# A four-layer graph network on one core: the constant added to copied rows by GpSimd in the weighing stage

## What was changed

All 22 adds of this block go from VectorE's program to a new program on GpSimd, which runs them one after another, each as soon as its chunk has landed. The loads, the stores, the three buffers and the semaphores stay as they are. In the dense pass the adds stay on VectorE; its calls only name the engine.

```diff
-    def add(self, dve):
+    def add(self, eng, engine):
...
-        dve.wait_ge(self.s_in[slot], 16 * (turn + 1))
-        self.nc.vector.tensor_tensor(rows, rows, self.m.base[:, :, :].to_broadcast([P, count, D]), ALU.add).then_inc(self.s_sum, 1)
+        eng.wait_ge(self.s_in[slot], 16 * (turn + 1))
+        engine.tensor_tensor(rows, rows, self.m.base[:, :, :].to_broadcast([P, count, D]), ALU.add).then_inc(self.s_sum, 1)
...
+    @block.gpsimd
+    def _(pool):
+        for _ in bulk.chunks:
+            bulk.add(pool, nc.gpsimd)
+
     @block.vector
     def _(dve):
         v = nc.vector
         steps = Steps(dve, s_step)
-        for _ in range(2):
-            bulk.add(dve)
         dve.wait_ge(s_score, 1)
...
                     dve.wait_ge(s_kept, g - 1)
-                for _ in range(per_group):
-                    bulk.add(dve)
                 join.pick(dve, g)
```

More of the change, by code:

```diff
@@ L1343, in _ @@
                 if (T - 1 - t) % BACK_STEPS == 0:
-                    bulk.add(dve)
+                    bulk.add(dve, v)
                 steps.link(v.scalar_tensor_tensor(m.rows[:, t - 1, :], m.rows[:, t, :], m.same[o][:, t:t + 1],
```

## The program it belongs to

```python
edge_index = jnp.stack([src, dst])
h = jnp.maximum(_layernorm(x, axis=-1), 0.0)
x = x + _L0_gnn_ref(h, src, dst, L0_gnn_W, L0_gnn_b, L0_gnn_gamma, L0_gnn_beta)
h = jnp.maximum(_layernorm(x, axis=-1), 0.0)
x = x + _L1_gnn_ref(h, src, dst, edge_weight, L1_gnn_Wk, ...)   # attention, softmax over the edges of a node
h = jnp.maximum(_layernorm(x, axis=-1), 0.0)
x = x + _L2_gnn_ref(h, src, dst, L2_gnn_kernel, L2_gnn_bias)
h = jnp.maximum(_layernorm(x, axis=-1), 0.0)
x = x + _L3_gnn_ref(h, edge_index, L3_gnn_W, L3_gnn_a, ...)
```

```python
w = e / s[dst]
h = jax.ops.segment_sum(w[..., None] * val, dst, num_segments=N)
```

## The kernel as it stood

| what | value |
|---|---|
| time, median of 3 runs | 3580.69 us (3577.72 to 3586.68) |
| the profiled execution's own time | 3577.5 us |
| its span in the profile | 3575.8 us |
| VectorE busy over the span | 2577.0 us (72%) |
| GpSimd busy over the span | 2149.2 us (60%) |
| adds of the constant row on VectorE, all 56 | 112.9 us, 2017 ns each |
| chunk load (896 KB), issue to landing, median | 4.9 us |
| chunk store (896 KB), issue to landing, median | 4.4 us |

### One profiled run, no edit

The page is one execution under the profiler, slowest core; times in us unless marked ns, Lnnn a source line. Parts: engine busy times, 40 slices in busy tenths (PEclk is TensorE's granted clock), DMA queues, the critical chain, the costliest instruction groups (busy, mean ns, idle before and its releaser), DMA issues. The chain is left out here.

```text
span 3575.8 us, 34242 instructions
## 1 busy us (share of the span) xinstructions
PE 1704.4 (48%) x7891; PEld 1169.4 (33%) x7891; DVE 2577.0 (72%) x7591; ACT 1107.9 (31%) x2159; POOL 2149.2 (60%) x1991
## 2 busy tenths in 40 slices
PE   0145001777000035666445344259946777775763
PEld 0033001555000035555422122036623444443653
DVE  6677787554787778888688888656638999994543
ACT  0000343222000035555322211034416777774000
POOL 6672775777687754444000177767737777760776
PEclk9998555888555557667656566555557888887555
DMA  8392442111677633333155122234434444440332
GB/s 349 107 385 58 109 106 71 40 39 40 210 273 277 232 119 103 104 115 110 57 215 195 35 87 86 71 112 149 142 81 123 106 107 121 106 107 17 93 97 72
DMA packets 169819, 449.44 MB, mean 126 GB/s; under 512 B 41712, under 2 KB 71925, under 8 KB 169698
## 3 DMA queue, kind: packets, MB, share of 16 engines
q1 hardware_dynamic: 90232, 246.47, 20.5%
q0 software_dynamic: 62720, 124.22, 14.0%
q10 hardware_dynamic: 16746, 77.48, 5.5%
HBM read 220.85 MB, written 231.72 MB: 127 GB/s over the span
## 5 line engine op out<-in xcount | busy, mean ns | idle before, releaser
L800 POOL DMA_INDIRECT out_x<-f_row,tail_idx x392 | 415.8, 1061 | 554.8 <-DVE f_row L1815 332.5
L792 POOL DMA_INDIRECT at_hg<-h_table,src_idx x196 | 219.5, 1120 | 246.9 <-ACT at_h L1518 185.9
L792 POOL DMA_INDIRECT dense_xd<-in_x,dst_idx x196 | 262.1, 1337 | 79.1 <-issue 60.9
L1552 PE MATMUL at_turned<-ident,at_h 128*128 128x128 f32 x392 | 96.9, 425 | 409.9 <-ACT at_h L1518 359.0
L2253 PE MATMUL kan_val<-kan_cube,w_kan 128*128 128x512 f32 (+1 forms) x672 | 276.3, 570 | 0.0
L800 POOL DMA_INDIRECT h_table<-t_d,tail_idx x196 | 222.2, 1134 | 74.2 <-issue 56.9
L792 POOL DMA_INDIRECT kan_ys<-out_x,src_idx x196 | 228.1, 1164 | 59.7 <-issue 59.7
L2064 POOL DMA_INDIRECT kan_hd<-d_rows,place_dst x196 | 223.0, 1138 | 60.0 <-issue 60.0
L792 POOL DMA_INDIRECT l_got<-wide_rows,edge_no x196 | 185.0, 944 | 114.9 <-issue 59.1
L792 POOL DMA_INDIRECT l_yd<-out_x,dst_idx x196 | 193.1, 985 | 69.7 <-issue 59.4
L1552 PEld LDWEIGHTS at_turned<-ident,at_h 128*128 128x128 f32 x392 | 75.4, 221 | 426.5 <-ACT at_h L1518 373.5
(11 more groups left out here) (448 smaller groups left out, 5849.5 us busy)
## 6 DMA issues: line engine op xcount, KB each, us to landing
bulk_rows<-in_x SPq DMA_DIRECT2D x55, 896.0 KB, 4.9
out_x<-bulk_rows ACTq DMA_DIRECT2D x55, 896.0 KB, 4.4
h_table<-more_zeros SPq DMA_DIRECT2D x36, 704.0 KB
h_table<-table_zeros SPq DMA_DIRECT2D x35, 704.0 KB
x_src<-l_got SPq DMA_DIRECT2D x28, 448.0 KB, 3.0
x_dst<-dense_xd ACTq DMA_DIRECT2D x28, 448.0 KB, 2.6
at_xs<-x_src SPq DMA_DIRECT2D x28, 448.0 KB, 4.0
at_xd<-x_dst SPq DMA_DIRECT2D x28, 448.0 KB, 4.9
```

What stands on the lines that cost most here:

```text
L792: pool.indirect_dma_start(out[:, k, :], None, table, bass.IndirectOffsetOnAxis(ap=idx[:, t:t + 1], axis=0)).then_inc(sem, 16)
L800: pool.indirect_dma_start(table, bass.IndirectOffsetOnAxis(ap=idx[:, t:t + 1], axis=0), rows[:, k, :], None, bounds_check=N - 1, oob_is_er ...
L1552: ins = nc.tensor.transpose(turned_rows[:, k * D:(k + 1) * D], h[:, side * G + k, :], m.ident[:, :])
```

## A guess before measuring

The prediction took VectorE's program to bound the weighing stage: 3580.7 us, less about 41 us for adds moved away, plus 16 us for both engines reading on-chip memory together, made 3556 us, range 3537 to 3595.

## Measured

The edit cost 0.6% of the run time.

The changed kernel takes 3603.79 us (median of 5 runs, 3598.67 to 3605.14) against 3580.69 us before (median of 5 runs in all, the 3 of the table above among them): slower, ratio 1.006 with a 95% interval of 1.0045 to 1.0074. The profiled execution took 3598.67 us, its span 3596.9 us.

A forecast was written before the change was run, and what follows sets the result against it.

The forecast's parts named there:

- VectorE's program sets the pace: Weighing stage: a group with a chunk takes 8.60 us, one without 6.67 us, short waits for ScalarE included.
- an add of 2.02 us lies on its path almost whole: Weighing stage: moving the add takes 1.93 us off each of 20 groups, 38.6 us; the chain behind does not lengthen.
- costless adds: Weighing stage and ahead of the scans: about 41 us off, 3540 us, if GpSimd's adds cost VectorE nothing.
- GpSimd would keep pace: Weighing stage: GpSimd must do one add within 6.67 us; at an estimated 3.8 us it fits.
- the price of running both engines together: Weighing stage: both engines reading on-chip memory slows VectorE's two-input instructions by 0.8 us a group, losing 16 us.
- The rival that the prediction gave: Weighing stage: VectorE stands still during each 3.8 us GpSimd add; 20 groups of 10.5 us, about 3618 us; slower 0.18.
- The two adds ahead of the scans: Before the scans: these adds end at 1795.91, the needed scores are ready at 1793.58, so moving them gives 2.3 us.

## Looking back

### Why the prediction was wrong

The prediction was 3556 us, from 3537 to 3595 us; the kernel took 3603.79 us, against 3580.69 us before. The main cause: while one GpSimd add runs, VectorE's instructions that work from SBUF alone, the memory that holds the tiles, do not run (shown for the kinds that met an add: scans, steps of the running sum, small copies), and VectorE stands still until the add has ended. In the block of softmax and weighing, where the adds were moved, VectorE stood still for 77.6 us of the 87.7 us that GpSimd's 22 adds took, and was rid of 44.0 us of adds of its own; the block grew from 255.3 to 289.5 us.

- That VectorE's program sets the pace, and that an add of 2.02 us lies on its path almost whole, was right. With GpSimd's adds cut down to one element each (the rest of the sum left out), everything else as in the changed kernel, the block took 211.1 us, 44.2 us less than before, where the prediction had about 41 us for costless adds. The rest fits a wait for ScalarE that fell from 24.3 to 20.7 us.
- That GpSimd would keep pace, with 3.8 us an add, was right: its 21 adds of 1792 elements took 4033 ns in the mean, and it waited 187.6 us for loads. The Trainium skill (GPSIMD Engine Reference, 3.1) has 4497 ns for 2048 elements, an estimated 3.9 us for 1792; the trace agrees within 3%.
- The step that failed is the price of running both engines together. The prediction let a GpSimd add slow VectorE's two-input instructions by 0.8 us a group, 16 us in all, as if the engines shared the reads. Measured: 77.6 us over 22 adds, 3.5 us an add. It is a hold and no sharing: a step of 0.34 us took 3.71 us and ended with the add, and GpSimd adds of 10 rows on a tile that nobody uses, put beside the kernel before, lengthened its block by 51.2 us. The Trainium skill (SBUF — State Buffer, SBUF: two separate sides) calls the memory ports that the two engines share an exclusive lock and not a bandwidth split, held for the whole instruction; the trace agrees for the add of two inputs, 4.0 us, and not wholly for GpSimd's adding of a number, beside which the steps of the sum were done 1.2 us before its record ended.
- The rival that the prediction gave, VectorE standing still for a whole add of 3.8 us, at 3618 us, was the mechanism, but it was held to be the less likely case: slower had a chance of 0.18. That its 38 us are near the 34.2 us of the block is in part luck: it had 20 groups of 10.5 us; measured, groups of 13.4 us with two adds and of 6.66 us with none alternate, 10.0 us in the mean, the groups cost 25.2 us in all, and another 9.0 us came ahead of them, in the softmax and the scans, where the rival had no loss. Of GpSimd's 87.7 us only 10.1 were not lost to VectorE: beside an add it still runs what reads one input from PSUM, the memory that the matmuls write to, at full speed (the four choices of the join that began inside an add took 409 to 414 ns, against 415 in the mean before). That the time is 3604 us and not 3618 is mostly due to some 13 us that came off outside the block.
- The two adds ahead of the scans were counted as a gain of 2.3 us, without a look at where GpSimd would do them. It did three as soon as their chunks had landed, beside the softmax's scans, which took 15.0 us instead of 3.8.
- It is the length of one GpSimd instruction that does the harm. With each chunk's add cut into seven of two rows the longest step of the sum fell from 4144 to 914 ns, VectorE stood still for 27.3 us, and the kernel took 3543.4 us, ratio 0.9899 to before (0.9883 to 0.9916): the move pays once VectorE is let in between.

Open is what lies outside the block. Span less block was 3320.5 us before, and 3307.4 us after; with GpSimd's adds of one element, with a number added by GpSimd in place of the row of constants, with the adds cut in seven, and with spare adds beside the kernel before it was 3315.5, 3310.3, 3312.7 and 3306.1 us. So 5 to 14 us came off where no line was changed, and hid part of the loss: 34.2 us in the block are 21.1 us in the span. These are single executions (that of the one-element adds took 3528.37 us, its median 3519.09), and those of the kernel before ranged from 3574.36 to 3586.68 us, so the smaller of these differences may be scatter; the medians of the times, 23.1 us apart where the blocks are 34.2 us apart, point the same way. Part shows ahead of the block: it began at 1763.1 us before and at 1753.9 to 1758.5 us in the five others, and the issue of one scattered tile in layer 0's transform took a median of 982 ns before and 972 to 974 ns in them. Why is not known.

### What to carry to other kernels

Before work goes from VectorE to an idle GpSimd, see what VectorE will be doing meanwhile: an add of GpSimd that takes 4.0 us cost up to 3.8 us of VectorE (a step of 0.35 us took 4.14), 3.5 us on the average, here more than the 2.02 us that VectorE needed for the work itself. If the move is made, cut GpSimd's work into short instructions (0.8 us here). To place it beside instructions of VectorE that read PSUM, and not beside a chain of short ones in SBUF, follows from the same rows, but no run here tried it. An engine's idle share on the page says nothing of whether it can run together with another one.

### What the runs showed of the hardware that was not expected

- VectorE's copy of 7 floats a partition, with a single input, took up to 3141 ns beside an add (160 otherwise), and one of 1024 floats took 5180 ns (693 otherwise) beside GpSimd's adding of a number, while instructions with one input in PSUM (0.75 and 0.41 us) ran beside the same adds at their usual length. The Trainium skill (GPSIMD Engine Reference, Key points) names VectorE instructions in a 2-port performance mode or with two SBUF inputs as those that contend; the two-input steps agree, and whether the copy ran in such a mode no record shows.
- On GpSimd adding a number to 1792 floats took 4791 ns, adding a second tile 4033 ns: fewer inputs were not faster. Beside the adding of a number to 1792 floats VectorE's two-input steps of the sum were done 1.2 us before its record ended, while its copies of 7 floats were held to the end; beside the adding of a tile the steps too ended only behind it, by 0.15 us.
- Even GpSimd's setting of a tile to zero, 1.17 us long, held VectorE, in the one case there was: the softmax's first instruction on VectorE, which makes a mask of 196 marks a partition, began beside it and took 1.24 us instead of 0.26.
- When GpSimd came second it waited too: pieces of 256 elements, 4.0 / 7 = 0.57 us each by the whole add, took 0.50 us at the least and a median of 0.77 us between VectorE's steps.
